# Two softmax attentions rewritten as a pipeline over four sequences, with a PSUM slot for each score pass and the second pass's mask put on by GpSimd

## The chip, the cores and the metric

The kernel runs on one core of a Trainium2 chip. The metric is device microseconds of one execution; a few executions are timed and their median is given. TensorE is called PE, VectorE DVE, ScalarE ACT, GpSimd POOL and SyncE SP, as in the profile.

## The reference

Input is a batch of 16 sequences of 256 tokens with 128 channels, float32. Eight blocks follow each other, each with a residual and a layer normalisation: `x = layernorm(x + block(x))`. The blocks are: attention with rotary positions (16 heads of 8 channels, softmax, causal), a routed mixture of experts (512 hidden channels), attention from a normalised latent of 32 channels (16 heads, softmax, causal), a channel mix, a sigmoid attention, a second mixture of experts, a linear attention and a two-layer perceptron. The change concerns the two softmax attentions. What they compute, cut to its core:

```
# block 1 (rope)
q, k, v = x@wq + bq, x@wk + bk, x@wv + bv          # 16 heads of 8
q, k = rope(q), rope(k)
a = softmax(where(causal, q k^T / sqrt(8), min))
x = layernorm(x + (a v)@wo + bo)
...
# block 3 (latent)
lat = (x@W_dkv - mean) * rsqrt(var + eps) * gamma + beta    # 32 channels
q, k, v = rope(x@W_q), rope(lat@W_uk), lat@W_uv
a = softmax(where(causal, q k^T / sqrt(8), -inf))
x = layernorm(x + (a v)@W_o)
```

## The kernel before

All 16 sequences stay in SBUF (`X`). Each block is a phase, and each engine runs its own list of instructions for every phase, written out by hand, with waits on semaphores that count events (`xt_ps`, `qs`, `probs` and so on). An engine takes its list strictly in order, so the order of the calls in `rope_step` and `latent_step` is the schedule.

A softmax attention treats one sequence per step. Queries and keys are projected twice (plainly and with swapped halves), multiplied by cosine and sine on DVE (`t12`, line 793), added (`rot`, L801), and split into a rounded and a remaining part (`hi` on ACT, L638; `lo` on DVE, L818). PE spreads them with a constant matrix (`stack`, L342 and L343) so that each head has a block of 32 rows: `QS` and `KS`.

The scores are computed twice. In the first pass, queries lie on the partitions, and DVE takes the negated maximum of each row (`row_max`, L839 and L842). The maxima are written into columns of `M` (`max_columns`, L852 and L854), transposed by PE (`maxima`, L396) and added to `QS`, which gives `QM` (`add_max`, L863). In the second pass keys lie on the partitions, so that ACT's exponential (`weights`, L652) gives weights that PE can multiply with `V` at once (`weighted`, L438 and L442). Each pass has six pieces of 128 x 1024 scores: for each pair of head rows two pieces with both halves of the keys or queries (width 256, called narrow masks here, since only their diagonal block is masked) and one with the remaining diagonal blocks. The mask is put in by two matmuls that open each piece (L354 with 256 columns, L357 with 512); the score matmuls (L368) add to it.

The pieces of both passes alternate between the two halves of the PSUM tensor `S`: piece n uses half n % 2. So the passes of a sequence follow each other: six first-pass pieces, the maxima, six second-pass pieces. Beside them, PE projects the next sequence and finishes the one before: output transposes (`out_transposes`, L459), division by the sums on DVE (`context`, L876 and L886), a second transpose (L465), the output matmul (L476), residual and normalisation (`residual`, L898; `norm_rstd` on POOL, L171 and L175; `norm_write` on DVE, L182). In the latent kind, the latent rows of the next sequence are computed (L282), normalised on DVE and POOL, transposed (L289) and projected within the same step.

## Time and profile before

| | us |
|---|---|
| median of 3 runs | 1914.68 |
| the runs | 1903.47, 1914.68, 1914.95 |
| span of the profiled execution | 1902.6 |

The profile page gives the busy time of each engine over the span:

| engine | busy us | share |
|---|---|---|
| PE, matmuls | 1564.3 | 82% |
| PE, weight loads | 1160.9 | 61% |
| DVE | 1043.9 | 55% |
| ACT | 714.9 | 38% |
| POOL | 303.7 | 16% |

The profile reports no time around the span for the profiled execution; the fastest run is 0.9 us above the span. Busy time is a union, with ends of matmuls modelled. A share over the whole span hides the stages, so it is read by stretches: the rope attention runs from 13.9 to about 411 us, the latent one from 681.5 to about 1215 us. The granted clock is a share of 2.4 GHz, so 0.50 is 1.2 GHz.

### The profile page before, as it was taken

Reading aid. Unit: us, or ns where it says so; the run is one execution under the profiler, and the core shown is the slowest. Engines: PE = TensorE matmul, PEld = TensorE weight load, DVE = VectorE, ACT = ScalarE, POOL = GpSimd, SP = SyncE. Lnnn points to the kernel's source line nnn. Section 1 sums busy time; section 2 is a strip of 40 time slices with the busy share of each in tenths; the row PEclk is TensorE's granted clock in tenths of the full one; section 3 lists DMA queues with packets and bytes.
Section 4 is the critical chain, followed back from the end, with each engine's and each line's share of the span. In section 5 each row is a group of like instructions: output and inputs, shape, how many; then the busy total and the mean of one; then the engine's idle time right before and its main releaser. Section 6 shows DMA issues by size and latency. Waiting matters only on the chain.

```text
span 1902.6 us, 34189 instructions
## 1 busy us (share of the span) xinstructions
PE 1564.3 (82%) x12532; PEld 1160.9 (61%) x12532; DVE 1043.9 (55%) x2878; ACT 714.9 (38%) x1275; POOL 303.7 (16%) x585
## 2 busy tenths in 40 slices
PE   5999999980466149899999999748999799999977
PEld 3666666660366126565656565436666599998667
DVE  4677777724244335555555555483444366665766
ACT  0344443321122113332333333435767455554332
POOL 0000010004322620000000000140111111111333
PEclk7999999955799656867686867687999899999989
DMA  9000000000111100000000000000000000000001
GB/s 312 25 1 1 2 2 1 2 1 28 48 45 45 45 9 1 1 1 1 1 1 1 1 1 1 1 1 1 2 2 2 1 1 2 2 2 2 1 12 34
DMA packets 32884, 30.45 MB, mean 16 GB/s; under 512 B 4736, under 2 KB 29520, under 8 KB 32080
## 3 DMA queue, kind: packets, MB, share of 16 engines
q1 hardware_dynamic: 30672, 24.08, 4.0%
q0 software_dynamic: 2048, 4.20, 0.7%
q8 instruction: 101, 1.65, 0.4%
q14 instruction: 63, 0.52, 0.1%
HBM read 18.05 MB, written 10.22 MB: 15 GB/s over the span
## 4 chain that ended last, share of the span: by engine, by line
PE 67%; DVE 14%; issue 5%; POOL 5%; ACT 4%; DMA 3%; SPq 1%; POOLq 0%; DVEq 0%; ACTq 0%
PE S L368 11%; PE O L1627 6%; PE O L438 6%; PE S L354 4%; PE A L342 4%; PE S L357 4%; PE A L323 3%; PE A L343 3%; ACT probs L652 3%; DMA xin<-moe_rows 3%; DVE nm L842 3%; PE O L442 3%; DVE nm L839 2%; PE O L2042 2%; PE O L396 2%
## 5 line engine op out<-in xcount | busy, mean ns | idle before, releaser
L652 ACT ACTIVATE probs<-S 128x1024 f32<-128x1024 f32 x288 | 291.1, 1026 | 249.4 <-PE S L368 243.8
L839 DVE TENSOR_REDUCE nm<-S 128x4 f32<-128x1024 f32 x128 | 150.5, 1215 | 104.2 <-PE S L368 104.0
L171 POOL TENSOR_TENSOR ve<-mv,eps 128x2 f32<-128x2 f32 x112 | 26.0, 232 | 1110.9 <-DVE mv L163 1110.9
L1695 ACT ACTIVATE probs<-S,eb 128x256 f32<-128x256 f32 x256 | 107.7, 473 | 118.6 <-PE S L1611 118.6
L438 PE MATMUL O<-probs,V 128*32 128x256 f32 x1536 | 135.7, 429 | 4.8 <-ACT probs L652 3.4
L1627 PE MATMUL O<-ew,probs 128*128 128x128 f32 x1024 | 138.6, 278 | 0.3 <-ACT probs L1695 0.2
L659 ACT COPY OT<-O 128x512 f32<-128x512 f32 x96 | 56.3, 587 | 209.0 <-PE O L442 209.0
L368 PEld LDWEIGHTS S<-QM,KS 32*128 32x128 f32 x1024 | 88.7, 227 | 72.5 <-issue 72.5
L342 PE MATMUL A<-hi,spread 128*128 128x256 f32 x384 | 120.2, 340 | 15.1 <-DVE lo L818 9.0
L368 PE MATMUL S<-QM,KS 32*128 32x256 f32 (+1 forms) x1024 | 129.3, 358 | 0.0
L1627 PEld LDWEIGHTS O<-ew,probs 128*128 128x128 f32 x1024 | 125.5, 192 | 5.2 <-ACT probs L1695 3.5
L182 DVE TENSOR_SCALAR X<-res,mv,rstd 128x128 f32<-128x128 f32 x224 | 90.2, 442 | 67.1 <-POOL rstd L175 66.4
L368 PE MATMUL S<-KS,QS 32*128 32x256 f32 (+1 forms) x1024 | 112.8, 320 | 0.0
L368 PEld LDWEIGHTS S<-KS,QS 32*128 32x128 f32 x1024 | 76.3, 197 | 57.9 <-issue 57.9
L828 DVE CAST QS<-A 128x1024 fp32r<-128x1024 f32 x48 | 58.8, 1225 | 94.5 <-PE A L343 94.5
L343 PE MATMUL A<-lo,spread 128*128 128x256 f32 x384 | 109.3, 311 | 0.0
L342 PEld LDWEIGHTS A<-hi,spread 128*128 128x128 f32 x384 | 83.8, 218 | 32.0 <-ACT hi L638 10.7
L1842 DVE SCALAR_TENSOR_TENSOR probs<-O,sc,probs 128x128 f32<-128x128 f32 x224 | 68.5, 346 | 63.0 <-PE O L1627 58.7
L842 DVE TENSOR_REDUCE nm<-S 128x8 f32<-128x1024 f32 x64 | 78.0, 1218 | 25.1 <-PE S L368 25.0
L354 PE MATMUL S<-mask_k,ident_b 128*128 128x256 bf16 x384 | 87.7, 317 | 4.9 <-issue 3.2
L274 PE MATMUL A<-ident,xin 128*128 128x128 f32 x96 | 22.4, 318 | 80.4 <-ACT X L2106 57.0
L175 POOL TENSOR_TENSOR rstd<-ve,minus_half 128x2 f32<-128x2 f32 x112 | 82.7, 738 | 16.7 <-POOL ve L171 0.9
(328 smaller groups left out, 3334.6 us busy)
## 6 DMA issues: line engine op xcount, KB each, us to landing
ew<-in_w SPq DMA_DIRECT2D x2, 2048.0 KB
moe_rows<-zeros SPq DMA_DIRECT2D x1, 2944.0 KB, 13.2
xin<-moe_rows SPq DMA_DIRECT2D x23, 128.0 KB, 2.3
ew<-in_w SPq DMA_DIRECT2D x2, 1024.0 KB
out<-X SPq DMA_DIRECT2D x16, 128.0 KB, 1.8
moe_made<-ctx_sb SPq DMA_DIRECT2D x12, 128.0 KB, 1.9
moe_made<-ctxT SPq DMA_DIRECT2D x11, 128.0 KB, 1.8
probs<-in_spread SPq DMA_DIRECT2D x1, 1024.0 KB, 4.9
```

The source lines that it names most:

```text
L175: pool.tensor_tensor(c.rstd[:], c.ve[:], c.minus_half[:], ALU.pow).then_inc(e["rstd"].sem, 1)
L182: dve.tensor_scalar(c.X[:, s, t, :], c.res[:, t, :], c.mv[:, t, 0:1], c.rstd[:, t:t + 1], ALU.subtract, ALU.mult).then_inc(e["x"].sem, 1)
L342: pe.matmul(out, c.spread[:, 2 * j, g, :], c.hi[:, j, :], start=True, stop=False)
L343: mm = pe.matmul(out, c.spread[:, 2 * j + 1, g, :], c.lo[:, j, :], start=False, stop=True)
L354: pe.matmul(out[:, :, diagonal, :], c.ident_b[:], mask[:].unsqueeze(1).broadcast_to((P, 2, P)), start=True, stop=False, skip_group_check=True)
L368: mm = pe.matmul(slot[:, b, n * width:(n + 1) * width], lhs[rows, g, tile * P:(tile + 1) * P], right, start=False, stop=True, skip_group_c ...
L438: pe.matmul(c.O[g * ROWS:(g + 1) * ROWS, pr, b * L:(b + 1) * L], c.V[:, par, 0, 4 * g + r, :], c.probs[:, 3 * pr + g // 2, b, 2 * (g % 2): ...
L652: act.activation(c.probs[:, n].rearrange("p b g l -> p b (g l)"), c.S[:, n % 2], ACT.Exp if soft else ACT.Tanh, scale=self.scale).then_inc ...
L839: dve.tensor_reduce(c.nm[:, 1, 2 * pr:2 * pr + 2, 2 * u:2 * u + 2], slot.rearrange("p b (g k) -> p b g k", g=2), AX.X, ALU.max, negate=Tru ...
L842: dve.tensor_reduce(c.nm[:, 0, 2 * pr:2 * pr + 2, :], slot.rearrange("p b (g k) -> p b g k", g=G), AX.X, ALU.max, negate=True).then_inc(e[ ...
L1627: mm = pe.matmul(c.O[:, x % 2, t * P:(t + 1) * P], w["h"][:, x % 2, j, t * P:(t + 1) * P], w["w2"][:, x * NJ + j], start=j == 0, stop=j == ...
L1695: act.activation(w["h"][:, x % 2, j], c.S[:, x % 2, bank, col:col + L], ACT.Relu, bias=w["b1"][:, x * self.NJ + j:x * self.NJ + j + 1]).th ...
```

## The change

The two softmax attentions become a new class, `SoftAttention`; the sigmoid attention keeps `Attention`. Each engine now loops over steps k and over six iterations j in a step, and four sequences are in flight:

- iteration j runs the second-pass piece j of sequence k, and one first-pass piece of the sequence after it (`pass1_of`). First-pass pieces always use `S[:, 0]`, second-pass pieces `S[:, 1]`;
- projections are made for sequence k+3, rotation, spreading and values for k+2, the maxima for k+1, the output work for k-1;
- the second pass has no mask matmuls. After the exponential, POOL sets the masked weights to 0 with a select (`causal`), on the diagonal blocks only;
- the copies of Q and of V go from DVE to ACT, and the normalised rows are written by POOL. `M` is bfloat16. Transposes read `X`, without the copy `xin`;
- the bias of V and the latent's gamma and beta are folded into weights and into one added row at the start of an attention (`fold`). The latent rows `z` and the weights `ukf`, `uvf` are padded with zeros to 128;
- `KS` and `V` have three buffers and `QM` two. The second mixture's `w1_lo` lies in `QM`.

In the diff, cut to its core, the loops stand in the order POOL, PE, ACT, DVE; k runs from -3 to 16.

```diff
-        self.KS = sb("KS", [P, 2, G, L], F32R)
-        self.QM = sb("QM", [P, G, L], F32R)
-        self.V = sb("V", [P, 2, T, NH, ROWS])
+        self.KS = sb("KS", [P, 3, G, L], F32R)
+        self.QM = sb("QM", [P, 2, G, L], F32R)
+        self.V = sb("V", [P, 3, T, NH, ROWS])
...
+    def pass1_of(self, k, j):
+        return (k + 1, j + 1) if j < 5 else (k + 2, 0)
...
+        def causal(s, n):
+            pool.wait_ge(e["probs"].sem, e["probs"].at(s, n + 1))
+            if n % 3 < 2:
+                block = c.probs[:, n].rearrange("p b (g t) q -> p (b g) t q", t=T)[:, :, 0, :]
+                heads = G
+            else:
+                block, heads = c.probs[:, n].rearrange("p b g q -> p (b g) q"), 2 * G
+            pool.affine_select(block, block, [[0, heads], [1, P]], ALU.is_ge, 0.0, base=0, channel_multiplier=-1)\
+                .then_inc(e["sel"].sem, 1)
...
+        def norm(s):
+            norm_rstd(c, e, pool, s)
+            pool.wait_ge(e["rstd"].sem, e["rstd"].at(s))
+            for t in range(T):
+                pool.tensor_scalar(c.X[:, s, t, :], c.res[:, t, :], c.mv[:, t, 0:1], c.rstd[:, t:t + 1],
+                                   ALU.subtract, ALU.mult).then_inc(e["x"].sem, 1)
+        for k in range(self.first, self.last + 1):
+            for j in range(6):
+                if self.select and self.live(k):
+                    causal(k, j)
+                if j == 0 and self.live(k - 1):
+                    residual_rows(k - 1)
+                if j == 3 and self.kind == "latent" and self.live(k + 3):
+                    latent_rows(k + 3)
+                if j == 4 and self.live(k - 1):
+                    norm(k - 1)
...
+        def pass1(s, n):
+            if n == 0:
+                pe.wait_ge(e["ks"].sem, e["ks"].at(s))
+                if s > 0:
+                    pe.wait_ge(e["rmax"].sem, e["rmax"].at(s - 1))
+            else:
+                pe.wait_ge(e["rmax"].sem, e["rmax"].at(s, n))
+            scores(c.S[:, 0], c.QS[:, s % 2], c.KS[:, s % 3], n, 1, c.mask_q).then_inc(e["p1"].sem, 1)
...
+        def pass2(s, n):
+            if n == 0:
+                pe.wait_ge(e["qm"].sem, e["qm"].at(s, 1))
+                if s > 0:
+                    pe.wait_ge(e["probs"].sem, e["probs"].at(s - 1))
+            else:
+                if n == 1:
+                    pe.wait_ge(e["qm"].sem, e["qm"].at(s))
+                pe.wait_ge(e["probs"].sem, e["probs"].at(s, n))
+            scores(c.S[:, 1], c.KS[:, s % 3], c.QM[:, s % 2], n, 0, None if self.select else c.mask_k)\
+                .then_inc(e["p2"].sem, 1)
+        def weighted(s, pr):
+            done = e["sel"] if self.select else e["probs"]
+            pe.wait_ge(done.sem, done.at(s, 3 * pr + 3))
...
+        fold()
+        for k in range(self.first, self.last + 1):
+            for j in range(6):
+                s, n = self.pass1_of(k, j)
+                if self.live(s):
+                    pass1(s, n)
+                if self.live(k):
+                    pass2(k, j)
+                if j == 0:
+                    if self.live(k + 2):
+                        values(k + 2)
+                    if self.live(k - 1):
+                        weighted(k - 1, 1)
+                elif j == 1:
+                    if self.live(k - 1):
+                        out_transposes(k - 1)
+                    if latent and self.live(k + 3):
+                        x_transposes(k + 3)
+                        latent_rows(k + 3)
+                elif j == 2:
+                    if self.live(k - 1):
+                        ctx_transposes(k - 1)
+                    if self.live(k + 2):
+                        stack(k + 2, 0)
+                elif j == 3:
+                    if self.live(k - 1):
+                        output(k - 1)
+                    if self.live(k + 2):
+                        stack(k + 2, 1)
+                elif j == 4:
+                    if self.live(k):
+                        weighted(k, 0)
+                    if self.live(k + 3):
+                        (latent_transposes if latent else x_transposes)(k + 3)
+                else:
+                    if self.live(k + 3):
+                        projections(k + 3)
+                    if self.live(k + 1):
+                        maxima(k + 1)
...
+                if j == 1 and self.live(k - 1):
+                    o_copy(k - 1, 1)
+                if self.live(k):
+                    weights(k, j)
+                if j == 0:
+                    if self.live(k + 2):
+                        v_copy(k + 2)
+                elif j == 1:
+                    if self.live(k + 2):
+                        round_hi(k + 2)
+                    if latent and self.live(k + 3):
+                        x_copy(k + 3)
+                        latent_copy(k + 3)
+                elif j == 2:
+                    if self.live(k - 1):
+                        ctx_copy(k - 1)
+                    if self.live(k + 2):
+                        q_copy(k + 2)
...
+                if self.live(s):
+                    row_max(s, n)
+                if j == 0:
+                    if self.live(k + 2):
+                        products(k + 2, 1)
+                        rotate(k + 2)
+                elif j == 1:
+                    if self.live(k + 2):
+                        round_lo(k + 2)
+                    if self.live(k - 1):
+                        context(k - 1)
...
+                else:
+                    if self.live(k + 1):
+                        add_max(k + 1)
+                    if self.live(k + 3):
+                        products(k + 3, 0)
...
-        shared = dict(iota=sb("iota", [P, NE]), w1_lo=sb("ew1_lo", [P, NE * d["w1_2"].shape[2]], F32R),
+        shared = dict(iota=sb("iota", [P, NE]), w1_lo=c.QM[:].rearrange("p n g l -> p (n g l)"),
...
-        phases = [("l0", Attention(c, "rope0", "rope", 0, w0)), ("moe0", Routed(c, "moe0", 0, routed)),
-                  ("l1", Attention(c, "latent1", "latent", 1, w1)), ("l1", ChannelMix(c, "mix1", wm)),
+        phases = [("l0", SoftAttention(c, "rope0", "rope", 0, w0, SELECT)), ("moe0", Routed(c, "moe0", 0, routed)),
+                  ("l1", SoftAttention(c, "latent1", "latent", 1, w1, SELECT)), ("l1", ChannelMix(c, "mix1", wm)),
```

Three places show how the order changes. The first is PE in a rope step before, from the last second-pass piece of a sequence on; `mask_k` rows belong to the second pass of one sequence, `mask_q` rows to the first pass of the next.

```order
L357 MATMUL S<-mask_k,ident_b 128x512 x2
L368 MATMUL S<-QM,KS 128x128 x8
L354 MATMUL S<-mask_q,ident_b 128x2x128 x2
L368 MATMUL S<-KS,QS 128x256 x4
L354 MATMUL S<-mask_q,ident_b 128x2x128 x2
L368 MATMUL S<-KS,QS 128x256 x4
L438 MATMUL O<-probs,V 32x256 x4
L442 MATMUL O<-probs,V 32x128 x4
```

Here each piece opens with two mask rows, and first-pass pieces come after the last second-pass piece. The same engine in the change, in the latent attention, iteration 1 and the start of iteration 2 of a step:

```order
L1158 MATMUL S<-mask_q,ident_b 128x512 x2
L1168 MATMUL S<-KS,QS 128x128 x8
L1168 MATMUL S<-QM,KS 128x256 x4
L1251 MATMUL A<-ident,OT 128x128 x8
L1096 MATMUL O<-ident,X 128x128 x2
L1102 MATMUL O<-dkv,xT 128x32 x2
L1155 MATMUL S<-mask_q,ident_b 128x2x128 x2
L1168 MATMUL S<-KS,QS 128x256 x4
L1168 MATMUL S<-QM,KS 128x128 x8
L1265 MATMUL O<-ident,ctx_sb 128x128 x2
```

A second-pass piece now follows each first-pass piece without mask rows of its own. The latent rows (L1102), which read `xT`, come right behind the transposes that make it, and the context transposes (L1265) one iteration behind the output transposes (L1251).

The second place is ACT in the latent attention in the change, the same two iterations:

```order
L1378 COPY OT<-O 128x512
L1371 ACTIVATE probs<-S 128x1024
L1351 CAST hi<-rot 128x512
L1324 COPY xT<-O 128x256
L1330 COPY lat<-O 128x64
L1371 ACTIVATE probs<-S 128x1024
L1384 COPY ctxT<-O 128x256
L1357 CAST QS<-A 128x1024
```

The copy of the transposed rows (L1324) now stands behind an exponential of sequence k and the rounding of k+2; before, it opened a step. The copy of Q (L1357) is new on ACT.

The third place is POOL in the rope attention in the change, where the list before had three rows per sequence of the normalisation and two copies of `X`:

```order
L1035 AFFINE_SELECT probs<-probs 128x1024
L1035 AFFINE_SELECT probs<-probs 128x4x128
L1024 TENSOR_TENSOR xres<-X,bo_0 128x256
L1035 AFFINE_SELECT probs<-probs 128x4x128
L1035 AFFINE_SELECT probs<-probs 128x1024
L1035 AFFINE_SELECT probs<-probs 128x4x128 x2
L172 TENSOR_TENSOR ve<-mv,eps 128x2
L176 TENSOR_TENSOR rstd<-ve,minus_half 128x2
L1054 TENSOR_SCALAR X<-res,mv,rstd 128x128 x2
```

Six selects per sequence are new there, and the write of the normalised rows comes from DVE.

## Rows read from the trace of the kernel before

**Rows 1.** Stretches: length; PE, PEld, DVE, ACT, POOL busy (count); clock; DMA; GB/s.

```profile
13.90:418.00 404.10, 367.99 (x3298) 247.72 (x3299) 258.41 (x480) 152.39 (x199) 30.74 (x63) 0.93 0.10 33
681.50:1215.00 533.50, 484.87 (x3360) 311.75 (x3360) 278.44 (x646) 158.79 (x210) 44.30 (x96) 0.71 0.00 1
182.01:204.57 22.56, 21.24 (x204) 14.32 (x204) 16.11 (x31) 9.28 (x12) 1.94 (x4) 1.00 0.01 2
```

**Rows 2.** DVE timeline (start, us): M of sequences 1 and 15, last X.

```profile
69.17 0.20 DVE L852 CAST M<-nm 128x32 fp32r<-128x32 f32 x1
...
384.64 0.20 DVE L852 CAST M<-nm 128x32 fp32r<-128x32 f32 x1
...
410.14 0.60 DVE L182 TENSOR_SCALAR X<-res,mv,rstd 128x128 f32<-128x128 f32 x2 [1.23 <-POOL rstd L175]
...
743.76 0.20 DVE L852 CAST M<-nm 128x32 fp32r<-128x32 f32 x1
...
1189.71 0.20 DVE L852 CAST M<-nm 128x32 fp32r<-128x32 f32 x1
...
1214.46 0.65 DVE L182 TENSOR_SCALAR X<-res,mv,rstd 128x128 f32<-128x128 f32 x2 [1.22 <-POOL rstd L175]
```

**Rows 3.** PE timeline, steady rope step (brackets: idle before, releaser).

```profile
176.11 1.09 PE L459 MATMUL A<-ident,OT 128*128 128x128 f32 x8
177.04 0.38 PE L354 MATMUL S<-mask_q,ident_b 128*128 128x256 bf16 x2
...
182.46 1.11 PE L396 MATMUL O<-ident_r,M 128*128 128x128 f32 x8 [0.88 <-DVE M L854]
...
184.32 0.38 PE L354 MATMUL S<-mask_k,ident_b 128*128 128x256 bf16 x2
184.63 0.50 PE L368 MATMUL S<-QM,KS 32*128 32x256 f32 x4
...
186.37 0.59 PE L357 MATMUL S<-mask_k,ident_b 128*128 128x512 bf16 x2
186.89 0.66 PE L368 MATMUL S<-QM,KS 32*128 32x128 f32 x8
```

**Rows 4.** Timeline of PE in a latent step, two of its waits.

```profile
802.92 0.39 PE L354 MATMUL S<-mask_q,ident_b 128*128 128x256 bf16 x2 [0.99 <-DVE nm L842]
...
808.15 1.11 PE L396 MATMUL O<-ident_r,M 128*128 128x128 f32 x8 [0.79 <-DVE M L854]
```

**Rows 5.** Busy time by stretch around these waits, and behind them.

```profile
802.70:809.50 6.80, 5.19 (x33) 3.21 (x34) 5.90 (x17) 0.73 (x2) 1.24 (x3) 1.00 0.00 0
809.50:823.20 13.70, 13.70 (x80) 8.57 (x78) 7.31 (x18) 4.60 (x5) 1.58 (x3) 0.50 0.01 2
```

**Rows 6.** POOL by line and shape, whole span (busy us, mean ns, idle before).

```profile
L175 POOL TENSOR_TENSOR rstd<-ve,minus_half 128x2 f32<-128x2 f32 x112 | 82.7, 738 | 16.7 <-POOL ve L171 0.9
...
L224 POOL COPY xin<-X 128x256 f32<-128x256 f32 x48 | 18.9, 397 | 22.3 <-DMA X<-in_x 18.4 <-ACT X L2106 2.9 <-PE A L274 1.0
...
L1916 POOL COPY t<-ew 128x512 f32 x23 | 14.3, 624 | 0.2 <-issue 0.2
...
L232 POOL TENSOR_TENSOR xres<-X,bo 128x256 f32<-128x256 f32 x16 | 11.6, 727 | 0.1
```

**Rows 7.** ACT and DVE by line and shape, 0:1220 us.

```profile
L652 ACT ACTIVATE probs<-S 128x1024 f32<-128x1024 f32 x192 | 193.5, 1024 | 238.3 <-PE S L368 235.1
...
L638 ACT CAST hi<-rot 128x512 fp32r<-128x512 f32 x32 | 19.6, 614 | 14.0 <-DVE rot L801 14.0
...
L626 ACT COPY xT<-A 128x256 f32<-128x256 f32 x32 | 12.1, 377 | 7.6 <-PE A L274 7.6
...
L842 DVE TENSOR_REDUCE nm<-S 128x8 f32<-128x1024 f32 x64 | 78.0, 1218 | 25.1 <-PE S L368 25.0
...
L2199 DVE TENSOR_TENSOR KS<-ew,QS 128x512 fp32r<-128x512 f32 x23 | 24.0, 1042 | 9.1 <-PE S L2029 6.7 <-issue 1.6 <-ACT QS L2075 0.8
L818 DVE TENSOR_TENSOR lo<-rot,hi 128x512 fp32r<-128x512 f32 x32 | 22.2, 693 | 16.8 <-ACT hi L638 16.3 <-issue 0.5
```

More of the change, by code:

```diff
@@ L35 @@
 MASKED = -1e30
+SELECT = True
 class Event:
@@ L2285, in build @@
         w0 = dict(wqk_both=sb("wqk0", [P, 2, 2, P]), wv=sb("wv0", [P, P]), wo=sb("wo0", [P, P]),
-                             bqk=sb("bqk0", [P, 2, 2]), bv=sb("bv0", [P, P]), bo=sb("bo0", [P, P]))
+                             bqk=sb("bqk0", [P, 2, 2]), bvc=sb("bvc0", [P, 1]), bo=sb("bo0", [P, P]),
+                             column=sb("column0", [P, P]), bo2=sb("bo2_0", [P, P]))
         w0["wqk"] = [w0["wqk_both"][:, 0], w0["wqk_both"][:, 1]]
@@ L2289, in build @@
             load("l0", dst[:], d[name])
[L2290 removed]
+        load("l0", w0["bvc"][:], d["bv0"].rearrange("(p o) -> p o", o=1))
         load("l0", w0["bo"][:], row("bo0"))
         w1 = dict(wq=sb("wq1", [P, 2, P]), uk=sb("uk1", [LAT, 2, P]), uv=sb("uv1", [LAT, P]),
[L2294 to L2299 removed]
+                  dkv=sb("dkv1", [P, LAT]), wo=sb("wo1", [P, P]), bqk=sb("bqk1", [P, 2, 2]),
+                  gammac=sb("gammac1", [LAT, 1]), betac=sb("betac1", [LAT, 1]), ukf=sb("ukf1", [P, 2, P]), uvf=sb("uvf1", [P, P]),
+                  column=w0["column"], bo2=w0["bo2"], lstats=sb("lstats", [P, T, 6]), lmv=sb("lmv", [P, T, 2]), lve=sb("lve", [P, T]),
+                  lrstd=sb("lrstd", [P, T]), lat=sb("lat", [P, T, LAT]), z=c.xin[:, 0], latT=sb("latT", [P, L]))
+        w1["wqk"] = [w1["wq"], w1["ukf"]]
         for dst, name in ((w1["wq"], "wq1"), (w1["uk"], "uk1"), (w1["uv"], "uv1"), (w1["dkv"], "dkv1"), (w1["wo"], "wo1")):
             load("l1", dst[:], d[name])
[L2302 to L2303 removed]
+        load("l1", w1["gammac"][:], d["gamma1"].rearrange("(p o) -> p o", o=1))
+        load("l1", w1["betac"][:], d["beta1"].rearrange("(p o) -> p o", o=1))
         wm = dict(wr=sb("wr", [P, P]), wk=sb("wk", [P, P]), wv=sb("wvm", [P, P]), mu=sb("mu", [P, 2]),
@@ L2447, in _ @@
             dve.memset(w1["bqk"][:], 0.0).then_inc(made, 1)
+            dve.memset(w1["ukf"][:], 0.0).then_inc(made, 1)
+            dve.memset(w1["uvf"][:], 0.0).then_inc(made, 1)
             dve.memset(moe[2]["bg"][:], 0.0).then_inc(made, 1)
```

384 lines of the change are left out of this document (372 added, 12 removed).

## Prediction

> **What bounds the kernel now.** The first view to read is the table of busy time by stretch [rows 1]. The two softmax attentions, the only stages that the change rewrites, fill 13.9 to 418 us and 681.5 to 1215 us, 938 us of the span of 1902.6. In both PE is busy nine tenths of the time (368.0 of 404.1 us, 484.9 of 533.5), DVE about 60%, ACT about 35%, POOL under 10%. What tells them apart is the granted clock: 0.93 in the first, 0.71 in the second. The DVE timeline comes second: the copy of the row maxima into M occurs once per sequence, so its starts give the period [rows 2]. From sequence 1 to 15 it is (384.64 - 69.17)/14 = 22.53 us in the rope attention and (1189.71 - 743.76)/14 = 31.85 us in the latent one, for almost the same work.
>
> One steady rope step is 22.56 us with PE busy 21.24 at the full clock, 2.4 GHz [rows 1]; the largest wait in it is 0.88 us for M [rows 3]. The latent step loses more. From 802.70 to 809.50 PE is busy 5.19 of 6.80 us: it waits 0.99 us for a row maximum that stands on DVE behind the context work, and 0.79 us for M [rows 4]. That stretch has the full clock, and the 13.70 us behind it run at 0.50, 1.2 GHz, with PE busy throughout [rows 5]. So the rope step is bound by the length of PE's program, and the latent step by short waits after which PE runs at the lower level for about half of the step.
>
> **The change, term by term.** *Masks.* In the second pass, the two mask matmuls that open a slot go: a narrow pair takes 184.63 - 184.32 = 0.31 us of PE's program, a wide one 186.89 - 186.37 = 0.52 us [rows 3]. Per sequence that is 4 x 0.31 + 2 x 0.52 = 2.3 us at the full clock. PE's 21.24 us become 18.9.
>
> *Selects on POOL.* 4 selects of 512 elements and 2 of 1024, that is 4096 elements per sequence. No select is in the trace. A one-input copy takes 0.40 us for 256 elements and 0.62 for 512, or 0.89 ns per element; a two-input operation 0.73 us for 256, about 2.1 ns per element behind the 0.2 us of start that the two copies give [rows 6]. The bounds are therefore 4.6 and 9.8 us per sequence. The select reads one tensor but also makes an index and compares it, so I take the upper one. POOL also keeps the residual rows (0.73) and the power (0.74), and gets the normalised write from DVE (two operations of 128 elements, about 0.9 by the two-input rate): 2.6 us with the small sum, and some 1.5 more in the latent kind, where it also scales the latent rows. In all 12.4 and 13.9 us in a step of 19 to 20. They are covered: the first three selects are wanted by the weighted sum two iterations after the last of their exponentials, the other three one iteration later, behind the next score passes, projections and maxima. At 9.8 us that cover is nearly used up for the sixth select; beyond about 2.3 ns per element PE would start to wait for it. The GPSIMD Engine Reference of the Trainium skill (section 3.1) gives about 2.6 cycles per element for a two-input operation and 12 where the code branches on data. The first is 2.2 ns at the page's 1.2 GHz, an estimate that the rows' 2.1 agrees with; the second speaks against this change and stands beside rival D.
>
> *DVE and ACT.* DVE loses the Q copy, the V copies and the normalised write, ACT gets Q and V. At 16.11 and 9.28 us per step before [rows 1] neither comes near the step. DVE and POOL can hold each other up: the subtraction of 512 elements takes 0.69 us in the attention, and 1.04 us in the mean in the routed stage, beside POOL copies [rows 7]. The same may happen to the sum and the subtraction of the rotation. The Trainium skill's page SBUF — State Buffer (section on the two separate sides) calls this an exclusive lock for two-input DVE operations, which these numbers agree with.
>
> *One slot per pass.* Each pass has half of S for itself. A first-pass slot is free again about 0.3 + 1.22 us after its last matmul, a second-pass slot after 0.3 + 1.02 [rows 7], and PE comes back to either after a sixth of a step, over 3 us. No wait from it in the middle; at both ends of an attention, where only one pass runs, there is one.
>
> *What is late next.* Four sequences in flight take away the waits of [rows 4]. I followed one step through the new order with the durations of [rows 3, 7]. Latent: in the second iteration ACT does the exponential (1.02), the rounding (0.61) and then the copy of the transposed rows (0.38), 2.3 us after the scores with the hand-over; PE has the output transposes (177.04 - 176.11 = 0.93) and two more, about 1.3 us, to do meanwhile, and then waits some 0.9 us for that copy. Rope: the context transposes wait on DVE for the subtraction behind the same rounding and for the context, 3.4 us after the scores, against 2.4 us of PE work: 0.6 to 1.0 us. So one wait of about 0.9 us per step, in place of the 0.88 of the rope step and the 0.99 and 0.79 of the latent one.
>
> *Sum.* Rope: 18.9 + about 0.6 (0.9 less the tail of the last matmul, which counts as busy) = 19.5 us, between 18.9 with no wait and 20.5 with DVE held up. Latent: 0.8 us more for the latent matmuls and transposes, 20.3 us, between 19.5 and 21.5, if the clock stays full; a wait of 0.9 in a dense step is what the rope step has now [rows 1, 3]. Gains: 14 x (22.53 - 19.5) = 42 and 14 x (31.85 - 20.3) = 162. Against them stand the ends, about 18 us (bounds 5 and 30): the folding of biases holds PE at the start of each attention by 1 and 3 us (estimate: three to seven short dependent instructions), and the first pass of sequence 0 now runs alone with one slot at the lower clock, some 5 us each, and more until the clock has risen; the drain, 410.14 - 384.64 = 25.5 and 1214.46 - 1189.71 = 24.8 us [rows 2], stays within 3 us. Memsets and loads at the start lie before the first rows of x land. The w1_lo buffer that now shares QM is filled when QM is long read. Net 42 + 162 - 18 = 186 us.
>
> The profiled span, 1902.6 us, is 0.9 below the fastest of the three runs and 12.1 below their median; against the profiled execution's own time the result is 1903.5 - 186 = 1717. As two of three runs lie at 1915, I state it against the median: **1728 us**, its own range 1695 to 1760.
>
> **Rivals.** *A, the forecast, 0.62.* For it: the rope step before already holds the full clock with a wait of 0.88.
>
> *B, the clock does not hold in the latent attention, 0.20.* For it: the new wait comes where PE does transposes, and the step before lost the clock after two such waits close together [rows 4, 5]. If 0.71 stays, 19.5 us of PE program take 27.5; the gain is 14 x 4.35 = 61 instead of 162: 1829 us.
>
> *C, POOL becomes the bound but not by much, 0.10.* At 5 ns per element the selects take 20.5 us, and the steps 23.1 and 24.5: 14 x (0.6 - 7.35) + 18 = -77, 1838 us. Small waits from 2.3 ns on lie between A and this.
>
> *D, slower, 0.05.* The select branches per element. It decides from the point where both steps together pass 54.4 - 1.3 us, which is 5.7 ns per element, above any row of POOL but the power (0.74 us for two elements [rows 6]). At twice C's price, 10 ns, POOL needs 41 us of selects, 43.6 and 45 per step: 14 x (21 + 13.2) + 18 = 497, 2410 us. By the skill's 12 cycles per element, an estimate from that page, it would be about this.
>
> *E, the change does not overlap as it says, 0.03.* DVE and ACT wait in order, so one late hand-over stops a whole iteration; with 3 us of waits per step the rope step stays at 22, and the latent one falls to 27: 1914.7 - 7 - 68 + 18 = 1858 us.
>
> **Numbers.** The time is A's, 1728. Leaving out D and the worst of B, C and E, the range is 1690 to 1840. One per cent, 19 us, is what runs that lie 11 us apart can tell from no change. Faster by more than that: A, B, most of C and E, 0.92; within it: 0.02; slower: D and what I have overlooked, 0.06.
>
> **What would show it.** Period of the M copies 19.5 and 20.3 us; granted clock 1.00 through the middle of both attentions; no mask_k matmuls; PE's main wait for the copied xT or for ctx_sb, under 1.1 us; selects under 1.3 us (512) and 2.4 us (1024). The forecast is wrong if the weighted matmuls wait for POOL, if the latent stretch shows a clock under 0.9, or if PE's busy time per step stays over 20 us at the full clock.

## The result, and the profile after

The changed kernel takes **1669.41 us** (median of 4 runs, 1659.61 to 1674.95), the kernel before 1912.36 us in the same series (median of 4, 1903.47 to 1914.95). The ratio is 0.873, 95% interval 0.869 to 0.876. I had forecast 1728 us with a range of 1690 to 1840: the direction was right, the gain was larger than the range allowed.

The profiled execution has a span of 1657.9 us, 244.7 less than the span before; for both kernels it is the fastest of the four executions. First the table of busy time by stretch for the changed kernel, to be read beside [rows 1]: length; PE, PEld, DVE, ACT, POOL busy (count); clock; DMA; GB/s. The first two rows are the two attentions, the others one steady step of each.

```profile
13.90:360.00 346.10, 303.13 (x3109) 219.54 (x3109) 225.55 (x384) 176.81 (x232) 125.48 (x176) 0.91 0.11 37
640.00:969.00 329.00, 295.10 (x3148) 215.67 (x3148) 231.52 (x439) 178.28 (x254) 153.05 (x237) 0.94 0.01 2
175.32:193.46 18.14, 16.91 (x196) 12.38 (x192) 14.10 (x25) 10.79 (x15) 7.84 (x11) 1.00 0.00 1
775.73:793.96 18.23, 17.48 (x202) 13.02 (x198) 14.64 (x28) 11.15 (x17) 9.65 (x15) 1.00 0.01 2
```

The latent attention now has the clock of the rope one (0.94 in place of 0.71), and its step is as short. PE's busy time in a rope step fell from 21.24 to 16.91 us, while DVE, ACT and POOL together do more than before (32.7 us per step against 27.3). The DVE timeline of the changed kernel gives the periods, as in [rows 2] (M of sequences 1 and 15 in each attention):

```profile
66.64 0.24 DVE L1488 CAST M<-nm 128x32 bf16<-128x32 f32 x1
...
320.07 0.24 DVE L1488 CAST M<-nm 128x32 bf16<-128x32 f32 x1
...
684.59 0.24 DVE L1488 CAST M<-nm 128x32 bf16<-128x32 f32 x1
...
936.78 0.24 DVE L1488 CAST M<-nm 128x32 bf16<-128x32 f32 x1
```

(320.07 - 66.64)/14 = 18.10 us, forecast 19.5; (936.78 - 684.59)/14 = 18.01, forecast 20.3. The end of each attention is now a write on POOL, in its timeline:

```profile
350.62 1.58 POOL L1054 TENSOR_SCALAR X<-res,mv,rstd 128x128 f32<-128x128 f32 x2
...
966.76 1.58 POOL L1054 TENSOR_SCALAR X<-res,mv,rstd 128x128 f32<-128x128 f32 x2
```

So the account on the spans: the rope steps give 14 x 4.43 = 62.0 us, the latent ones 14 x 13.84 = 193.8. The drains behind the last M grew from 26.1 to 32.1 and from 25.4 to 31.6 us, 12 together; the first M comes 2.5 us earlier (66.64 against 69.17), and all else adds 2 us. 255.8 - 11 = 245.

Where PE's 4.35 us per rope step went is seen when each group of matmuls is given the time from its start to the start of the next, without the waits (mean of 8 steps: 114.27 to 294.80 us before, 120.97 to 266.35 after, and the same eight steps of four experiments told below):

| us per rope step | before | after | e1 masks back | e2 same rows | e3 other rows | e4 maxima fp32r |
|---|---|---|---|---|---|---|
| score matmuls, both passes | 6.03 | 4.69 | 5.95 | 5.20 | 3.82 | 4.48 |
| mask matmuls | 4.67 | 2.34 | 4.69 | 2.34 | 2.34 | 2.35 |
| maxima | 0.95 | 0.45 | 0.45 | 0.45 | 0.45 | 1.03 |
| projections | 2.05 | 1.83 | 1.83 | 1.83 | 1.83 | 1.64 |
| all else | 7.54 | 7.58 | 7.40 | 7.57 | 7.63 | 7.58 |
| PE's program | 21.24 | 16.89 | 20.32 | 17.39 | 16.07 | 17.08 |
| waits | 1.33 | 1.28 | 0.39 | 0.57 | 1.07 | 1.26 |

The forecast had only the second line (2.33 us). The score matmuls, 64 before and after, became 1.34 us cheaper. The PE timeline of the changed kernel shows how, at the wait of the rope step and ahead of it:

```profile
185.13 0.39 PE L1155 MATMUL S<-mask_q,ident_b 128*128 128x256 bf16 x2
185.46 0.38 PE L1168 MATMUL S<-KS,QS 32*128 32x256 f32 x2
185.47 0.44 PE L1168 MATMUL S<-QM,KS 32*128 32x128 f32 x4
185.68 0.28 PE L1168 MATMUL S<-KS,QS 32*128 32x256 f32 x2
185.75 0.38 PE L1168 MATMUL S<-QM,KS 32*128 32x128 f32 x4
187.25 0.44 PE L1265 MATMUL O<-ident,ctx_sb 128*128 128x128 f32 x2 [1.12 <-DVE ctx_sb L1514]
```

Here the first-pass piece works on the second pair of head rows (contraction rows 64 to 127) and the second-pass piece on the first pair (0 to 63). Their matmuls start 0.01 us apart and run side by side; in [rows 3] two pieces follow each other with a mask between. Within a piece this was so before the change too: its matmuls alternate between two blocks of 32 rows, and in the piece at 184.63 of [rows 3] the first two start 0.003 us apart, the next two 0.22 us later. New is that four blocks are at work at once. The Trainium skill's page TensorE: Matmul & The Clock Gate (Part 3: Packing small matmuls — row/col tiling) says that several matmuls can run at the same time in the array, in different tiles of it. These rows agree with it, and it is the rule that my sum lacked.

The last row is the forecast wait for `ctx_sb`, 1.12 us; I had said 0.6 to 1.0. The list of PE's waits in the changed kernel (total, times, longest; 690 to 930 us) has the forecast one of the latent step in front:

```profile
PE O L1102 <- ACT xT L1324: 7.8, 12, 0.7
```

The selects, among POOL's groups of the changed kernel from 100 to 300 us (busy us, mean ns, then its idle time), run at the rate of a one-input copy [rows 6]: 0.90 ns per element, from the difference of the two shapes, behind 0.17 us of start. Four and two of them are 4.7 us per sequence, the lower of my two bounds and half of the 9.8 that I took. The normalised write is dearer than the 0.45 us per operation that I took:

```profile
L1035 POOL TENSOR_SCALAR_AFFINE_SELECT probs<-probs 128x512 f32<-128x512 f32 x45 | 28.5, 634 | 98.0 <-ACT probs L1371 98.0
L1035 POOL TENSOR_SCALAR_AFFINE_SELECT probs<-probs 128x1024 f32<-128x1024 f32 x22 | 24.1, 1096 | 15.3 <-ACT probs L1371 15.3
L1054 POOL TENSOR_SCALAR X<-res,mv,rstd 128x128 f32<-128x128 f32 x22 | 17.4, 797 | 1.1
```

### The profile page after: what moved, and what is told of

Same layout as the page of the kernel before. It is cut to its first block, busy times and chain, and to the rows that moved or that the text cites. A ratio compares the mean times of both kernels' runs of the same rounds, so it can differ in the third digit from the quotient of the medians.

```text
span 1657.9 us, 33249 instructions
## 1 busy us (share of the span) xinstructions
PE 1321.1 (80%) x12158; PEld 1045.0 (63%) x12158; DVE 970.5 (59%) x2600; ACT 760.6 (46%) x1355; POOL 508.0 (31%) x841
## 4 chain that ended last, share of the span: by engine, by line
PE 64%; DVE 11%; issue 8%; POOL 7%; ACT 4%; DMA 4%; SPq 1%; POOLq 0%; DVEq 0%; ACTq 0%
PE O L2198 7%; PE S L1168 6%; PE A L1122 4%; PE O L1232 4%; DMA xin<-moe_rows 3%; PE O L2613 3%; PE S L369 2%; PE S L2180 2%; PE O L439 2%; PE A L1144 2%; POOL rstd L176 2%; PE A L1145 2%; PE S L2182 2%; PE S L2181 2%; PE S L1158 2%
## 5 line engine op out<-in xcount | busy, mean ns | idle before, releaser
L1035 POOL TENSOR_SCALAR_AFFINE_SELECT probs<-probs 128x512 f32<-128x512 f32 (+1 forms) x192 | 151.3, 788 | 354.6 <-ACT probs L1371 354.6
L1168 PE MATMUL S<-QM,KS 32*128 32x256 f32 (+1 forms) x1024 | 103.3, 300 | 3.0 <-ACT probs L1371 1.5
L1232 PE MATMUL O<-probs,V 128*32 128x256 f32 x1024 | 85.9, 409 | 9.8 <-POOL probs L1035 9.7
L2180 PE MATMUL S<-hi,QS 128*128 128x256 f32 x256 | 83.5, 326 | 0.0
L183 DVE TENSOR_SCALAR X<-res,mv,rstd 128x128 f32<-128x128 f32 x160 | 62.8, 432 | 32.8 <-POOL rstd L176 32.3
L1168 PEld LDWEIGHTS S<-QM,KS 32*128 32x128 f32 x1024 | 74.6, 192 | 11.2 <-DVE QM L1498 6.3
L2585 PE MATMUL A<-ident,xin 128*128 128x128 f32 x46 | 10.9, 324 | 87.8 <-DMA xin<-moe_rows 87.8
L1144 PE MATMUL A<-hi,spread 128*128 128x256 f32 x256 | 73.7, 319 | 4.5 <-DVE lo L1467 2.3
L2182 PE MATMUL S<-hi,QM 128*128 128x256 f32 x256 | 73.1, 285 | 0.0
L2181 PE MATMUL S<-lo,QS 128*128 128x256 f32 x256 | 72.7, 284 | 0.0
```

The costliest lines, as they stand in the source:

```text
L1035: pool.affine_select(block, block, [[0, heads], [1, P]], ALU.is_ge, 0.0, base=0, channel_multiplier=-1)\
L1144: pe.matmul(out, c.spread[:, 2 * j, g, :], c.hi[:, j, :], start=True, stop=False)
L1168: mm = pe.matmul(slot[:, b, i * width:(i + 1) * width], lhs[rows, g, tile * P:(tile + 1) * P], right, start=mask is None and i == 0, stop= ...
L1232: pe.matmul(c.O[g * ROWS:(g + 1) * ROWS, 0, b * L:(b + 1) * L], c.V[:, s % 3, 0, 4 * g + r, :], c.probs[:, 3 * pr + g // 2, b, 2 * (g % 2) ...
L2180: pe.matmul(out, self.w1_hi[x][:, chunk], c.hi[:, par], start=True, stop=False)
L2181: pe.matmul(out, self.w1_hi[x][:, chunk], c.lo[:, par], start=False, stop=False)
```

## The experiments

Each ratio is to the kernel before in the same series; the changed kernel's own is 0.873 [0.869, 0.876].

| | what | us | ratio, 95% interval | rope, latent step |
|---|---|---|---|---|
| e1 | masks back on PE | 1742.07 | 0.912 [0.909, 0.916] | 20.7, 22.1 |
| e2 | same head rows | 1675.91 | 0.878 [0.875, 0.882] | 18.0, 18.7 |
| e3 | other head rows | 1640.17 | 0.859 [0.856, 0.862] | 17.1, 17.6 |
| e4 | maxima in fp32r | 1672.77 | 0.876 [0.873, 0.880] | 18.3, 18.4 |
| e5 | waits moved | 1653.85 | 0.868 [0.864, 0.871] | 17.5, 18.1 |
| e6 | e3 and e5 | 1630.53 | 0.853 [0.851, 0.855] | 16.8, 17.6 |
| e7 | before, maximum first | 1859.58 | 0.975 [0.969, 0.982] | 22.6, 27.7 |
| e8 | latent maximum twice | 1688.28 | 0.883 [0.880, 0.886] | 18.2, 19.5 |
| e9 | latent rows unpadded | 1685.72 | 0.886 [0.879, 0.894] | 18.2, 19.2 |
| e10 | before, latent rows padded | 1833.99 | 0.962 [0.956, 0.968] | 22.6, 26.7 |
| e11 | before, e7 and e10 | 1792.66 | 0.941 [0.934, 0.947] | 22.6, 24.2 |
| e12 | selects twice | 1704.28 | 0.892 [0.886, 0.898] | 18.7, 19.2 |
| e13 | e8 and e9 | 1704.03 | 0.893 [0.888, 0.898] | 18.2, 20.1 |

The steps are means over ten periods of the M copies.

### What made the score matmuls cheaper: e1, e2, e3

```diff
-SELECT = True
+SELECT = False
```

> The changed kernel with the second pass's mask matmuls kept and no selects on GpSimd; all else is the same. Theory (score matmuls became cheaper because a second-pass piece now follows a first-pass piece with no mask matmuls between): PE gets 2.34 us of mask matmuls back per step and loses the 1.34 us that the score matmuls have saved (6.03 before, 4.69 after), 3.7 us in all; in the rope step some 0.5 of it falls into the wait of 1.13 us for ctx_sb. Steps of about 21.3 and 21.9 us, 15 x (3.2 + 3.7) = 104 us more: about 1773 us. Rival (the masks alone were the saving; the score matmuls are cheaper for another reason, such as the buffers): 2.34 us per step less the same 0.5, steps of 20.0 and 20.6, about 63 us more: 1732 us, with the score rows still at 4.7 us per step.

The score matmuls are back at 5.95 us per step and PE's program at 20.32, as the theory has it; by the rival they would have stayed at 4.7. The time itself lies nearer to the rival's 1732 than to 1773: in the rope step the waits gave back 0.9 us (1.28 to 0.39) and not 0.5, and the 83 us between the two profiled spans are 73 between the medians. For the next two, the pieces of the first pass only change places:

```diff
+FIRST = (3, 0, 1, 2, 4, 5)    # e2; e3: (0, 3, 4, 5, 1, 2)
...
-            scores(c.S[:, 0], c.QS[:, s % 2], c.KS[:, s % 3], n, 1, c.mask_q).then_inc(e["p1"].sem, 1)
+            scores(c.S[:, 0], c.QS[:, s % 2], c.KS[:, s % 3], FIRST[n], 1, c.mask_q).then_inc(e["p1"].sem, 1)
...
-            pr, u = n // 3, n % 3
+            pr, u = FIRST[n] // 3, FIRST[n] % 3
```

> The changed kernel with the first-pass pieces in the order 3,0,1,2,4,5, so that in all six iterations both passes work on the same head rows (the same 64 of the 128 contraction rows); in the changed kernel two of the six iterations have different ones. Theory (pieces on different head rows run beside each other in PE): each of the two iterations loses about 0.44 us, of which one in the rope step falls into the wait for ctx_sb: 15 x (0.44 to 0.88 + 0.88) = 20 to 26 us more, 1690 to 1696 us. Rival (only the missing mask matmuls between the pieces count, not the rows): within 3 us of 1669.

> The changed kernel with the first-pass pieces in the order 0,3,4,5,1,2, so that in all six iterations the two passes work on different head rows. Theory (pieces on different head rows run beside each other): the four iterations that now have the same rows each give up 0.2 to 0.35 us more, 0.9 to 1.4 us per step, 27 to 42 us less: 1628 to 1642 us, unless the waits for ctx_sb and for the copied xT take it up (then down to half of it). Rival (rows do not count): within 3 us of 1669.

With no iteration on different rows the scores take 5.20 us per step, with two 4.69, with all six 3.82. So the rows count, 0.51 us for two iterations, and the masks between the pieces count too, 0.75 us (5.95 to 5.20). In e2 the latent step grew by the 0.44 that one iteration was to cost; in the rope step the loss is hidden, since a wide piece now covers the wait for `ctx_sb` (0.09 left of 1.13). The total of e2, 6.5 us more, lies outside both of its ranges, and cannot be told from the kernel as changed. e3 came out in the upper part of its range. One iteration (j = 3, two narrow pieces) in three PE timelines, up to the first row of what follows; e1, the changed kernel, e3:

```profile
169.25 0.39 PE L1155 MATMUL S<-mask_q,ident_b 128*128 128x256 bf16 x2
169.58 0.50 PE L1168 MATMUL S<-KS,QS 32*128 32x256 f32 x4
170.01 0.39 PE L1155 MATMUL S<-mask_k,ident_b 128*128 128x256 bf16 x2
170.33 0.50 PE L1168 MATMUL S<-QM,KS 32*128 32x256 f32 x4
170.76 0.71 PE L1271 MATMUL O<-wo,ctxT 128*128 128x128 f32 x4
```

```profile
188.47 0.39 PE L1155 MATMUL S<-mask_q,ident_b 128*128 128x256 bf16 x2
188.79 0.50 PE L1168 MATMUL S<-KS,QS 32*128 32x256 f32 x4
189.13 0.40 PE L1168 MATMUL S<-QM,KS 32*128 32x256 f32 x4
189.46 0.71 PE L1271 MATMUL O<-wo,ctxT 128*128 128x128 f32 x4
```

```profile
165.11 0.39 PE L1156 MATMUL S<-mask_q,ident_b 128*128 128x256 bf16 x2
165.43 0.38 PE L1169 MATMUL S<-KS,QS 32*128 32x256 f32 x2
165.45 0.38 PE L1169 MATMUL S<-QM,KS 32*128 32x256 f32 x2
165.66 0.28 PE L1169 MATMUL S<-KS,QS 32*128 32x256 f32 x2
165.67 0.28 PE L1169 MATMUL S<-QM,KS 32*128 32x256 f32 x2
165.88 0.71 PE L1272 MATMUL O<-wo,ctxT 128*128 128x128 f32 x4
```

From the first mask to the next work it is 1.51, 0.99 and 0.77 us. Of the 0.52 between the first two, the mask pair is 0.32 (170.33 - 170.01); the other 0.20 is that each group of four score matmuls takes 0.43 us with other work on both sides, and 0.34 and 0.33 next to each other. The 0.22 to the third is the side-by-side run.

### The maxima: e4

```diff
-        self.M = sb("M", [P, T, G, P], BF16)
+        self.M = sb("M", [P, T, G, P], F32R)
...
-                                       c.M[:, t, g, :], c.ident_b[:], start=True, stop=True)
+                                       c.M[:, t, g, :], c.ident_r[:], start=True, stop=True)
```

> The changed kernel with M and the identity that it is multiplied with in fp32r as before, instead of bfloat16 (three small buffers lie elsewhere to make room). Theory (the type makes the eight transposing matmuls of the maxima cheaper: 0.95 us before, 0.45 after): 0.5 us more per step, 32 x 0.5 = 16 us more, 1685 us. Rival (they are shorter because of where they stand, behind the projections, or the added 0.5 us falls into a wait): within 4 us of 1669.

The rival is right: no difference in time that can be told. The maxima's own line rises by 0.58 us per step, but the projections ahead of them and the scores behind give back 0.40 (table above), so the program grows by 0.2 only. Why the neighbours get cheaper I have not settled.

### The waits that are left: e5, e6, e12

```diff
                 elif j == 1:
-                    if self.live(k + 2):
-                        round_lo(k + 2)
                     if self.live(k - 1):
                         context(k - 1)
+                    if self.live(k + 2):
+                        round_lo(k + 2)
...
                 elif j == 1:
+                    if latent and self.live(k + 3):
+                        x_copy(k + 3)
                     if self.live(k + 2):
                         round_hi(k + 2)
                     if latent and self.live(k + 3):
-                        x_copy(k + 3)
                         latent_copy(k + 3)
```

> The changed kernel with two pairs of steps exchanged: on DVE the context of the sequence before comes ahead of the subtraction lo, on ACT in the latent attention the copy of the transposed rows comes ahead of the rounding hi. Theory (these two hand-overs are the whole of the wait in a step): the wait of 1.13 us for ctx_sb in the rope step and that of 0.65 for xT in the latent one go, 15 x (1.1 + 0.65) = 26 us less: 1643 us. Rival (the chain from the exponential over hi and lo to the spreading matmuls is as long, and PE waits there instead): the spread matmuls, which come right behind the context transposes, wait for lo, 0.5 to 1.1 us per step; at most 8 us less, 1661 to 1669 us.

Between the two. PE's waits in e5, from 100 to 290 and from 690 to 910 us:

```profile
PE A L1144 <- DVE lo L1468: 1.8, 11, 0.2
PE S L1168 <- DVE QM L1499: 0.4, 1, 0.4
...
PE O L1102 <- ACT xT L1324: 5.5, 12, 0.5
```

In the rope step 1.13 us became 0.2, the rest being taken by the hand-over of `lo`, which is late next (step 18.17 to 17.53). In the latent step the copy comes one rounding earlier but PE still waits 0.46. ACT is no longer late: in the step at 784 us of e5 the exponential ends at 783.87, ACT then idles 0.21 us, and the copy runs from 784.08 to 784.45, 0.04 us behind the end of the transposes that it reads. PE waits for the copy itself and for the two hand-overs, so only other work on PE in between could cover it.

e6 has both edits, e3's and e5's.

> The kernel of the exchange above together with the first-pass pieces in the order 0,3,4,5,1,2 (different head rows in all six iterations), which alone gave 1640 us and left waits of 0.38 (ctx_sb), 0.28 (a row maximum), 0.27 (the copied OT) in the rope step and 0.46 (xT) and 0.27 (OT) in the latent one. Theory (the waits for ctx_sb and xT go): 15 x (0.38 + 0.46) = 13 us less than 1640: 1627 us. Rival (DVE and ACT are the next to bind, so the time moves to the waits for lo, OT or the row maximum): 1636 to 1644 us.

1630.53 us, 10 less than e3 and the fastest kernel of the study, 0.853 of the kernel before; it lies between the two, nearer to the theory. The wait for `ctx_sb` is gone; those for a maximum (0.3) and for OT (0.3) stay, and the one for xT too: it is 0.46 as in e3, so this half of the theory was wrong.

```diff
-            pool.affine_select(block, block, [[0, heads], [1, P]], ALU.is_ge, 0.0, base=0, channel_multiplier=-1)\
-                .then_inc(e["sel"].sem, 1)
+            for last in (0, 1):
+                if last:
+                    pool.wait_ge(e["sel1"].sem, e["sel1"].at(s, n + 1))
+                pool.affine_select(block, block, [[0, heads], [1, P]], ALU.is_ge, 0.0, base=0, channel_multiplier=-1)\
+                    .then_inc(e["sel" if last else "sel1"].sem, 1)
```

> The changed kernel with every select on GpSimd done twice in a row (the second changes nothing). Theory (the selects are covered): POOL gets 4.7 us more in steps of 18.1 and 18.2, of which it then uses 12.5 and 14.4; 1665 to 1675 us. Rival (the last select of each half ends just in time): the weighted matmuls wait for it, 0.3 to 1.1 us in each of two places of a step, 32 x 0.6 to 32 x 2.2 = 19 to 70 us more: 1688 to 1740 us.

The rival is right, in one of its two places. POOL has time to spare, but the last select of a sequence has not. PE's waits in e12, 690 to 930 us:

```profile
PE O L1105 <- ACT xT L1327: 9.2, 13, 1.3
PE O L1235 <- POOL probs L1038: 7.0, 11, 0.6
PE A L1113 <- POOL xin L1050: 2.0, 11, 0.2
```

In the changed kernel the last wide select runs from 779.15 to 780.25 and the weighted matmuls that want it start at 781.59: 1.3 us of cover. The doubling delays it by a narrow and a wide select, 1.7 us.

### What the clock of the latent attention hung on: e7 to e11, e13

In the kernel before, on DVE:

```diff
             row_max(k, 1)
+            row_max(k, 2)
             if has_tail:
                 context(k - 1)
-            row_max(k, 2)
```

> The kernel before with one exchange on DVE in the latent attention: the third row maximum of a sequence comes ahead of the context work of the sequence before, behind which it stood. Theory (short waits put the latent attention at the lower clock): the wait of 0.99 us for that maximum goes, one of about 0.8 for M stays, as in the rope step, and the clock of the stretch rises from 0.71 to over 0.9; steps of 23.5 to 25 us in place of 31.85, 14 x 7 to 14 x 8.3 = 98 to 117 us less: 1795 to 1817 us. Rival (the clock does not hang on this wait): the clock stays near 0.71 and only the waits go, 1.0 to 1.4 us per step, some 14 to 20 us less: 1892 to 1898 us.

```diff
-                mm = pe.transpose(c.O[0:LAT, 0, t * P:(t + 1) * P], w["lat"][:, t, :], c.ident[:])
+                mm = pe.transpose(c.O[:, 0, t * P:(t + 1) * P], w["lat"][:, t, :], c.ident[:])
...
-        w1 = dict(wq=sb("wq1", [P, 2, P]), uk=sb("uk1", [LAT, 2, P]), uv=sb("uv1", [LAT, P]),
+        w1 = dict(wq=sb("wq1", [P, 2, P]), uk=sb("uk1", [P, 2, P]), uv=sb("uv1", [P, P]),
...
-                             lscale=sb("lscale", [P, T, LAT]), lat=sb("lat", [P, T, LAT]), latT=sb("latT", [LAT, L]))
+                             lscale=sb("lscale", [P, T, LAT]), lat=sb("lat", [P, T, P]), latT=sb("latT", [P, L]))
...
```

> The kernel before with its latent rows padded to 128: lat, latT, uk and uv have zeros in rows 32 to 127, and the transposes, key projections and values work on 128 rows; the order and the waits stay. Theory P (the work on 32 rows behind the waits is what puts the clock down): the clock of the latent stretch rises from 0.71 to over 0.9, steps of 24 to 26 us in place of 31.85, 82 to 110 us less: 1801 to 1829 us. Rival W (the waits do it alone): 1906 to 1916 us, clock still 0.71 to 0.73.

e11 has both.

> The kernel before with both edits: latent rows padded to 128, and the third row maximum ahead of the context work, which alone gave 1860 us with steps of 28.2 us and a clock of 0.78 to 0.82. If waits and work on few rows act together (theory P and W both in part): the clock stays full, steps of 23 to 24.5 us, 14 x 7.4 to 14 x 8.9 = 103 to 124 us less than 1911: 1787 to 1808 us. If the padding does nothing (W alone): 1855 to 1865 us.

The stretch from 720 to 920 us of the kernel before, of e7, e10 and e11 (columns as above; the clock is the third number from the end):

```profile
720.00:920.00 200.00, 187.29 (x1327) 120.71 (x1328) 107.09 (x246) 63.86 (x84) 16.86 (x36) 0.73 0.00 1
```

```profile
720.00:920.00 200.00, 189.97 (x1473) 123.68 (x1473) 119.86 (x275) 68.98 (x91) 18.09 (x39) 0.81 0.00 1
```

```profile
720.00:920.00 200.00, 184.71 (x1582) 124.13 (x1581) 125.76 (x292) 76.54 (x100) 19.70 (x42) 0.90 0.00 1
```

```profile
720.00:920.00 200.00, 184.19 (x1724) 122.59 (x1722) 138.19 (x328) 82.56 (x109) 22.28 (x48) 1.00 0.01 1
```

The wait alone brought 52 us, between theory and rival; the padding alone 77, just outside its range; both together the full clock and 119 us, as expected. So in the order of the kernel before the clock hung on both, and the waits for M (0.75) and for another maximum (0.45), which stay in e11, do not put it down. The padding also makes PE's program shorter at the full clock, as is told below for the changed kernel (0.66 us per step), so some 9 of its 77 us may not be the clock, an estimate from that step. Then the same two in the changed kernel, in the opposite direction:

```diff
                 if self.live(s):
+                    if latent and n == 3:
+                        dve.wait_ge(e["p1"].sem, e["p1"].at(s, n + 1))
+                        dve.tensor_reduce(c.nm[:, 1, 2:4, 0:2], c.S[:, 0].rearrange("p b (g k) -> p b g k", g=2),
+                                          AX.X, ALU.max, negate=True).then_inc(e["again"].sem, 1)
+                        dve.wait_ge(e["again"].sem, e["again"].at(s))
                     row_max(s, n)
```

> The changed kernel with the maximum of the fourth first-pass piece taken twice on DVE in the latent attention (the second writes the same numbers). It ends at 788.9 in the step that I read, 0.1 us before PE wants its slot, so that PE waits about 1.1 us there, 2.6 us behind its wait of 0.65 for xT: two waits close together, as in the latent step before. Theory (such a pair of waits puts the clock down): the clock of the latent stretch falls toward 0.71, steps of 24 to 26 us, 14 x 6 to 14 x 8 = 84 to 112 us more: 1753 to 1781 us. Rival (in this step the clock holds all the same): 16 x 1.1 = 18 us more, 1687 us, with the clock of the steady part at 1.00.

```diff
-                mm = pe.transpose(c.A[:, 0, t * P:(t + 1) * P], w["z"][:, t, :], c.ident[:])
+                mm = pe.transpose(c.A[0:LAT, 0, t * P:(t + 1) * P], w["z"][:, t, 0:LAT], c.ident[:])
...
+                    rows = slice(0, LAT if (latent and j == 1) else P)
-                    mm = pe.matmul(c.A[:, sw, j * L:(j + 1) * L], w["wqk"][j][:, sw, :], src[:], start=True, stop=True)
+                    mm = pe.matmul(c.A[:, sw, j * L:(j + 1) * L], w["wqk"][j][rows, sw, :], src[rows, :], start=True, stop=True)
```

> The changed kernel without the padding of the latent rows: the transposes of z, the key projections and the values work on 32 rows again, as before. Theory P (the padding holds the clock up in the latent attention): the clock of the latent stretch falls toward 0.71 to 0.82, steps of 22 to 25 us in place of 18.2, 14 x 4 to 14 x 7 = 56 to 98 us more: 1725 to 1767 us. Rival W (the order over four sequences, which leaves one wait of 0.65 us per step, holds it; the padding gives nothing): 1664 to 1674 us with the clock at 1.00 in the steady part.

e13 has both.

> The changed kernel with both of two edits that alone left the clock at 1.00 and 0.98: the maximum of the fourth first-pass piece taken twice in the latent attention (a second wait of 1.1 us per step; alone 1688 us), and the latent rows not padded (work on 32 rows again; alone 1686 us). Theory (the clock falls where waits and work on 32 rows come together, as in the latent attention before): the clock of the steady latent part falls to 0.75 to 0.92, steps of 21 to 24 us in place of 18.0, 14 x 3 to 14 x 6 = 42 to 84 us more than 1669: 1711 to 1753 us. Rival (the order over four sequences holds the clock against both): the two costs add, 1669 + 19 + 16 = 1704 us or less, clock at 0.95 or more.

In all three the clock holds, as the rivals have it. The times of e8 and e13 are the rivals' too; e9's 1685.72 lies outside both of its ranges, since its rival gave the padding nothing. In e8 PE waits as meant (690 to 930 us):

```profile
PE S L1155 <- DVE nm L1475: 13.4, 12, 1.1
PE O L1102 <- ACT xT L1324: 7.8, 12, 0.7
```

and in e13, with both waits and the work on 32 rows, the stretch reads

```profile
720.00:920.00 200.00, 181.28 (x1958) 125.27 (x1948) 157.13 (x289) 111.15 (x159) 95.44 (x148) 1.00 0.01 1
```

In e9 it is 0.98, with two of its periods at 20.5 us. The 16 us that the padding is worth in the changed kernel are thus mostly not the clock. Most of them show in these rows of the PE timeline, here of the changed kernel and then of e9:

```profile
777.28 0.70 PE L1122 MATMUL A<-xT,wq 128*128 128x256 f32 x2
777.81 0.59 PE L1122 MATMUL A<-latT,ukf 128*128 128x256 f32 x2
778.24 0.59 PE L1122 MATMUL A<-xT,wq 128*128 128x256 f32 x2
```

```profile
733.11 0.70 PE L1123 MATMUL A<-xT,wq 128*128 128x256 f32 x2
733.74 0.69 PE L1123 MATMUL A<-latT,ukf 32*128 32x256 f32 x2
734.36 0.70 PE L1123 MATMUL A<-xT,wq 128*128 128x256 f32 x2
```

The second pair takes 0.43 us behind one on the same 128 rows, and 0.62 where 128 and 32 rows alternate. With four such pairs a step grows from 18.24 to 18.90 at the full clock, 9 us over 14 steps. The weight loads (PEld) show where the time goes. The load of `ukf` starts at 777.60 in the changed kernel, together with the second matmul of the pair before; in e9 PEld idles 0.33 us ahead of it, and it starts 0.31 us behind that matmul (733.43 and 733.74). The masks of e1 (128 rows) between score pieces (32 rows) make the same change of height; that this alone is their 0.75 us is not shown.

## Why the prediction was right and wrong

**The step that failed** is "PE's 21.24 us become 18.9": the change was priced by the mask matmuls that it removes, and the score matmuls were taken at their old length. They lost 1.34 us in addition, because pieces of two passes now stand next to each other, with no mask between (0.75 us, e1 against e2) and in two of six iterations on different rows (0.51 us, e2 against the changed kernel; e3 goes further the same way); 0.50 and 0.22 more came off the maxima and the projections (e4: only 0.2 of it by the type; the rest is open). The program is 16.89 us. That is 2.0 us in the rope step and 19.7 - 17.48 = 2.2 in the latent one. It makes the whole miss in the latent step (20.3 against 18.01), 14 x 2.3 = 32 us, and in the rope step, with 0.7 more of waits than I counted, 14 x 1.4 = 20 us.

**The ends** were taken at 18 us and are 11. I had added 14 us for the folds and for a first pass alone, without a row for either. In the trace after, the rope fold is done at 13.59, before the first transposes of `X` start (13.65), and costs PE nothing; the latent one takes 3.1 us (624.40 to 627.47), as estimated. The first pass alone does not show as a cost: the first M comes 2.5 us earlier in the rope attention, and from the end of the rope attention to the first steady M of the latent one it is as long as before (332.4 against 333.0); the drains, for which I had 3, cost 6 us each. 52 + 7 = 59 us, the distance between 1728 and 1669. The range's lower end allowed for the steps at 18.9 and 19.5 and for cheap ends, but for no cheaper matmul; as "PE's program" was the one term that I bounded by rows of the old order, it should have had a lower bound for the new one.

**Right**: the masks (2.34 us, forecast 2.3); the clock of 1.00 in both steady parts; what is late next, `ctx_sb` (1.1) and xT (0.65), as the only waits of size; POOL not the bound. Of POOL two sizes were off and cancelled: the selects take 4.7 us per sequence, not 9.8, but the cover is thinner than I worked out. At 9.8, about e12's doubled cost, PE already waits (0.5 to 0.6 us per step), so that it came out right is in part luck. DVE is held up by POOL as I had feared, but not at the rotation (`lo` takes 0.71 us, 0.69 before): the subtraction into `M` (L1490), which starts while a select runs, takes 0.64 us, 0.30 for sequence 0, where no select runs, and 0.30 in e3, where it meets none. PE does not wait for M, so this costs nothing.

**The latent gain** of 13.84 us per step came about as forecast in kind, but not through the waits alone, as I had it. With e11 the kernel before keeps its order and gets the full clock: 31.85 becomes 24.15. So 7.7 us are the clock with the removed wait of 0.99 and the shorter projections, and the other 6.1 are PE's program (22.23 us in e11, 17.48 after) and the waits (1.9, 0.75). The wait for the row maximum alone explains less than half of what e11 gains (e7: 52 of 119 us); the work on 32 rows was the larger part (e10), and the change removes both. I priced the padding at nothing; it would have carried 77 us in the kernel before. In the changed kernel it hardly matters for the clock (0.98 in e9, 1.00 in e13), and rival B did not come about even with a second wait put back (e8). Which property of the new order makes it safe is open.

## What to carry to other kernels

When a change puts other work next to a matmul, price the matmul in its new place: its length depends on what stands ahead of it and on whether the two use the same rows, and a length read in the old order is no lower bound in the new one. Score pieces that use a part of the contraction rows should alternate between the parts: three lines that permute the pieces gave 29 us. Before explaining a low clock by one wait, remove that wait alone; here two causes each held a part of it.

## What the runs showed of the hardware

- Matmuls on 32 rows each and on different rows start 0.01 to 0.02 us apart and run together: eight score matmuls on four blocks of 32 rows took 0.45 us (165.43 to 165.88), against 0.67 on two blocks (188.79 to 189.46).
- Where pairs of matmuls on 128 and on 32 contraction rows alternate, a pair takes 0.62 us and not 0.43, at the full clock; the weight load for the other height starts 0.31 us behind the start of the matmul before it, and not together with it (e9, changed kernel).
- In the order of the kernel before, zeros in 96 of 128 contraction rows raised the granted clock from 0.73 to 0.90 (e10), though the wait of 1.0 us for the row maximum stayed.
- A select on GpSimd costs what a copy does: 0.634 us for 512 elements (a copy 0.624 [rows 6]), 1.096 for 1024. A TENSOR_SCALAR with two scalars per partition costs 0.797 us for 128 elements there, and 0.65 for two of them on DVE [rows 2].
- A DVE subtraction with two inputs in SBUF that starts during a select on GpSimd ends about 0.15 us behind that select: 0.64 us and not 0.30, for 32 columns (L1490; sequence 0 has the 0.30).
